# Causal mask of an attention layer moved from TensorE products on the scores to GpSimd selects on the exponentials

### Which function is being tuned?

```python
# x: (16, 512, 128) float32
def attn(x, Wq, Wk, Wv, Wo, gamma, beta):          # H = 16, E = 64
    q, k, v = (einsum('bsd,hde->bhse', x, W) for W in (Wq, Wk, Wv))
    scores = einsum('bhse,bhte->bhst', q, k)
    causal = tril(ones((S, S), bool))
    scores = where(causal, scores / sqrt(E), -inf)
    out = einsum('bhst,bhte->bhse', softmax(scores), v)
    y = x + out.transpose(0, 2, 1, 3).reshape(B, S, H * E) @ Wo
    return (y - mean(y)) * rsqrt(var(y) + 1e-3) * gamma + beta

def ffn(x, gate_w, gate_up_w, down_w):             # 32 experts, top 8
    probs = softmax(x @ gate_w.T)
    top_w, top_idx = top_k(probs, 8);  top_w /= sum(top_w)
    comb = sum(one_hot(top_idx, 32) * top_w[..., None])
    out = 0
    for e in range(32):
        g, u = split(x @ gate_up_w[e].T, 2)
        out += (u * silu(g) @ down_w[e].T) * comb[:, e:e+1]
    return out

x = x + attn(layernorm(x), ...)
x = x + ffn(layernorm(x), ...)
```

### What was edited?

The third product of each block of scores, `ident_b` times `future`, is gone, with both operands and their loading. Instead GpSimd sets the exponentials of future keys to zero in the float32 slot, with two in-place selects per head of 128 x 256 elements each: `mask_far` on two blocks once the first two units of exponentials are there, `mask_near` on two others after the third. `p_high` on ScalarE now waits for both selects. The marks of the chosen experts (`chosen`) and the masked exponentials (`exm`) lie in the PSUM bank `XB`. The lists of calls of all engines are set anew; of them only a part of ScalarE's and GpSimd's is shown.

```diff
-        ident_b = sb("ident_b", [P, P], BF16)
-        future = sb("future", [P, P], BF16)
...
-        logits, dropped, chosen, shifted, ex, exm, comb = (
-            sb(name, [P, C, NE], F32) for name in ("logits", "dropped", "chosen", "shifted", "ex", "exm", "comb"))
+        logits, dropped, shifted, ex, comb = (
+            sb(name, [P, C, NE], F32) for name in ("logits", "dropped", "shifted", "ex", "comb"))
...
+        chosen, exm = (bank[XB][:, at:at + C * NE].rearrange("p (c e) -> p c e", c=C) for at in (P, 2 * P))
...
+        far_masked, masked = sem("far_masked"), sem("masked")
...
-            sp.dma_start(y0[:, 0, :], future_c).then_inc(consts_loaded, 16)
...
                     mm(dst, KA[:, pair, ab, keys], QA[:, pair, ab, t * P:S], True, False)
-                    mm(dst, KB[:, pair, ab, keys], QB[:, pair, ab, t * P:S], False, False)
-                    last = mm(dst[:, 0:P], ident_b[:, :], future[:, :], False, True)
+                    last = mm(dst, KB[:, pair, ab, keys], QB[:, pair, ab, t * P:S], False, True)
                 last.then_inc(score_mm, 1)
...
             def p_high(m, h):
                 slot = h % P_SLOTS
-                act.wait_ge(exp_done, (m * H + h + 1) * UNITS)
+                act.wait_ge(far_masked, m * H + h + 1)
+                act.wait_ge(masked, m * H + h + 1)
                 wait(act, pv_mm, m * H + h - P_SLOTS + 1)
                 copy(p_hi[:, slot, :], p32[:, slot, :]).then_inc(p_hi_done, 1)
...
-            dve.wait_ge(consts_loaded, 64)
-            dve.tensor_copy(ident_b[:, :], ident[:, :]).then_inc(masks_set, 1)
-            dve.tensor_copy(future[:, :], y0[:, 0, :]).then_inc(masks_set, 1)
-            dve.wait_ge(masks_set, 3)
+            dve.wait_ge(consts_loaded, 48)
...
+            def mask_far(m, h):
+                pool.wait_ge(exp_done, (m * H + h) * UNITS + 2)
+                far = p32[:, h % P_SLOTS, 0:1024].rearrange("p (a s) -> p a s", a=2)[:, :, 0:P]
+                pool.affine_select(far, far, pattern=[[0, 2], [1, P]], compare_op=ALU.is_ge, fill=0.0, base=0,
+                                   channel_multiplier=-1).then_inc(far_masked, 1)
+
+            def mask_near(m, h):
+                pool.wait_ge(exp_done, (m * H + h + 1) * UNITS)
+                near = p32[:, h % P_SLOTS, 896:1152].rearrange("p (a s) -> p a s", a=2)
+                pool.affine_select(near, near, pattern=[[0, 2], [1, P]], compare_op=ALU.is_ge, fill=0.0, base=0,
+                                   channel_multiplier=-1).then_inc(masked, 1)
...
@@ ScalarE, of its new list for a sequence n
+                qk_high(n + 1, 8, R1); qk_high(n + 1, 9, R0); exps(n, 12, 0); o_high(n, 4, V); gate_tanh(n - 1, 9, G)
+                exps(n, 12, 1); copy_maxima(n + 1, 1, V); exps(n, 12, 2); gate_tanh(n - 1, 10, G); qk_high(n + 1, 10, R1)
+                p_high(n, 12); exps(n, 13, 0); v_high(n + 1, 0, R0); exps(n, 13, 1); exps(n, 13, 2); qk_high(n + 1, 11, R1)
...
@@ GpSimd, of its new list for a sequence n
+                weigh_unit(n - 1, 8); keep_h(n + 1); mask_far(n, 12); mask_near(n, 12); p_low(n, 11); p_low(n, 12)
+                mask_near(n, 13); mask_far(n, 13); weigh_unit(n - 1, 9); weigh_unit(n - 1, 10); p_low(n, 13)
```

More of the change, by code:

```diff
@@ L215, in wait, with spread_sem @@
                 eng.wait_ge(s, value)
+        def spread_sem(p, j):
+            return comb_spread[j % RING]
         block = ctx.enter_context(nc.Block())
@@ new lines, in _ @@
+            exps(0, 10, 1); copy_maxima(1, 0, V); o_high(0, 3, V); exps(0, 10, 2); p_high(0, 9); qk_high(1, 7, G)
+            qk_high(1, 8, U); exps(0, 11, 0); p_high(0, 10); exps(0, 11, 1); halve_rest(7); exps(0, 11, 2); qk_high(1, 9, R0)
+            v_high(1, 0, R1); o_high(0, 4, V); exps(0, 12, 0); exps(0, 12, 1); qk_high(1, 10, G); copy_maxima(1, 1, V)
+            p_high(0, 11); exps(0, 12, 2); v_high(1, 1, R1); qk_high(1, 11, G); v_high(1, 2, U); qk_high(1, 12, R0)
+            exps(0, 13, 0); exps(0, 13, 1); exps(0, 13, 2); p_high(0, 12); o_high(0, 5, V); qk_high(1, 13, U); p_high(0, 13)
@@ new lines, in _ @@
+            exps(1, 4, 1); copy_maxima(1, 3, V); p_high(1, 3); o_high(1, 0, V); second_apply(0); exps(1, 4, 2)
+            v_high(1, 6, R1); v_high(1, 7, R0); h2_high(0); exps(1, 5, 0); p_high(1, 4); o_high(1, 1, V); exps(1, 5, 1)
+            exps(1, 5, 2); exps(1, 6, 0); gate_tanh(0, 0, G); h_high(2, V); exps(1, 6, 1); p_high(1, 5); qk_high(2, 0, R1)
+            exps(1, 6, 2); gate_tanh(0, 1, G); route(0); qk_high(2, 1, R0); exps(1, 7, 0); p_high(1, 6); exps(1, 7, 1)
+            copy_weights(0); o_high(1, 2, V); exps(1, 7, 2); exps(1, 8, 0); gate_tanh(0, 2, G); p_high(1, 7)
@@ new lines, in _ @@
+            qk_high(2, 2, R1); qk_high(2, 3, R0); gate_tanh(0, 3, G); exps(1, 8, 1); exps(1, 8, 2); exps(1, 9, 0)
+            exps(1, 9, 1); p_high(1, 8); exps(1, 9, 2); gate_tanh(0, 4, G); qk_high(2, 4, R1); qk_high(2, 5, R0)
+            gate_tanh(0, 5, G); copy_maxima(2, 0, V); o_high(1, 3, V); p_high(1, 9); exps(1, 10, 0); gate_tanh(0, 6, G)
+            exps(1, 10, 1); exps(1, 10, 2); exps(1, 11, 0); qk_high(2, 6, R1); qk_high(2, 7, R0); exps(1, 11, 1)
+            p_high(1, 10); exps(1, 11, 2); gate_tanh(0, 7, G); exps(1, 12, 0); exps(1, 12, 1); gate_tanh(0, 8, G)
@@ new lines, in _ @@
+            qk_high(2, 8, R1); qk_high(2, 9, R0); o_high(1, 4, V); exps(1, 12, 2); p_high(1, 11); gate_tanh(0, 9, G)
+            gate_tanh(0, 10, G); qk_high(2, 10, R1); exps(1, 13, 0); p_high(1, 12); qk_high(2, 11, R0); v_high(2, 0, R1)
+            gate_tanh(0, 11, G); copy_maxima(2, 1, V); exps(1, 13, 1); exps(1, 13, 2); p_high(1, 13); exps(1, 14, 0)
+            exps(1, 14, 1); o_high(1, 5, V); gate_tanh(0, 12, G); exps(1, 14, 2); v_high(2, 1, R0); exps(1, 15, 0)
+            input_apply(3); qk_high(2, 12, R1); exps(1, 15, 1); exps(1, 15, 2); gate_tanh(0, 13, G); v_high(2, 2, R0)
@@ new lines, in _ @@
+            gate_tanh(12, 15, G); exps(14, 1, 2); qk_high(14, 14, R1); qk_high(14, 15, R0); o_high(13, 7, V); exps(14, 2, 0)
+            exps(14, 2, 1); p_high(14, 1); exps(14, 2, 2); p_high(14, 2); copy_out(12); exps(14, 3, 0); residual_apply(13)
+            v_high(14, 4, R1); exps(14, 3, 1); copy_maxima(14, 3, V); exps(14, 3, 2); v_high(14, 5, R0); o_high(14, 0, V)
+            exps(14, 4, 0); p_high(14, 3); exps(14, 4, 1); second_apply(13); exps(14, 4, 2); h2_high(13); exps(14, 5, 0)
+            p_high(14, 4); o_high(14, 1, V); route(13); exps(14, 5, 1); v_high(14, 6, R1); gate_tanh(13, 0, G)
@@ new lines, in _ @@
+            v_high(14, 7, R0); exps(14, 5, 2); exps(14, 6, 0); h_high(15, V); p_high(14, 5); exps(14, 6, 1)
+            gate_tanh(13, 1, G); qk_high(15, 0, R1); qk_high(15, 1, R0); copy_weights(13); exps(14, 6, 2); p_high(14, 6)
+            gate_tanh(13, 2, G); exps(14, 7, 0); exps(14, 7, 1); exps(14, 7, 2); o_high(14, 2, V); gate_tanh(13, 3, G)
+            qk_high(15, 2, R1); qk_high(15, 3, R0); exps(14, 8, 0); exps(14, 8, 1); gate_tanh(13, 4, G); p_high(14, 7)
+            gate_tanh(13, 5, G); exps(14, 8, 2); qk_high(15, 4, R1); qk_high(15, 5, R0); exps(14, 9, 0); exps(14, 9, 1)
@@ new lines, in _ @@
+            p_high(14, 8); exps(14, 9, 2); gate_tanh(13, 6, G); copy_maxima(15, 0, V); o_high(14, 3, V); gate_tanh(13, 7, G)
+            exps(14, 10, 0); qk_high(15, 6, R1); exps(14, 10, 1); qk_high(15, 7, R0); p_high(14, 9); exps(14, 10, 2)
+            gate_tanh(13, 8, G); exps(14, 11, 0); p_high(14, 10); exps(14, 11, 1); exps(14, 11, 2); qk_high(15, 8, R1)
+            qk_high(15, 9, R0); gate_tanh(13, 9, G); exps(14, 12, 0); exps(14, 12, 1); p_high(14, 11); o_high(14, 4, V)
+            gate_tanh(13, 10, G); exps(14, 12, 2); exps(14, 13, 0); exps(14, 13, 1); exps(14, 13, 2); qk_high(15, 10, R1)
@@ new lines, in _ @@
+            gate_tanh(13, 14, G); o_high(14, 7, V); exps(15, 2, 0); exps(15, 2, 1); gate_tanh(13, 15, G); p_high(15, 1)
+            exps(15, 2, 2); qk_high(15, 14, R1); qk_high(15, 15, R0); p_high(15, 2); copy_out(13); exps(15, 3, 0)
+            exps(15, 3, 1); residual_apply(14); exps(15, 3, 2); exps(15, 4, 0); exps(15, 4, 1); p_high(15, 3); exps(15, 4, 2)
+            copy_maxima(15, 3, V); v_high(15, 4, R1); o_high(15, 0, V); second_apply(14); v_high(15, 5, R0); h2_high(14)
+            p_high(15, 4); exps(15, 5, 0); exps(15, 5, 1); v_high(15, 6, R1); exps(15, 5, 2); route(14); exps(15, 6, 0)
@@ new lines, in _ @@
+            o_high(15, 1, V); p_high(15, 5); gate_tanh(14, 0, G); exps(15, 6, 1); copy_weights(14); exps(15, 6, 2)
+            exps(15, 7, 0); exps(15, 7, 1); exps(15, 7, 2); p_high(15, 6); gate_tanh(14, 1, G); v_high(15, 7, R0)
+            gate_tanh(14, 2, G); exps(15, 8, 0); exps(15, 8, 1); o_high(15, 2, V); p_high(15, 7); gate_tanh(14, 3, G)
+            exps(15, 8, 2); p_high(15, 8); gate_tanh(14, 4, G); exps(15, 9, 0); exps(15, 9, 1); exps(15, 9, 2)
+            exps(15, 10, 0); gate_tanh(14, 5, G); exps(15, 10, 1); gate_tanh(14, 6, R1); exps(15, 10, 2); p_high(15, 9)
```

(52 more changed lines are left out.)

1006 lines of the change are left out of this document (468 added, 538 removed).

### Where does the old version spend its time?

One profiled execution on the slowest core, in us unless ns is written; L12 is line 12 of the kernel. 1 busy time (PEld: TensorE's weight loads), 2 busy tenths in 40 slices (PEclk: granted clock), 3 DMA queues, 4 the chain that ended last, 5 costly groups with the idle time before them and its releaser, 6 DMA issues.

```text
span 1854.3 us, 49123 instructions
## 1 busy us (share of the span) xinstructions
PE 1773.4 (96%) x17734; PEld 1030.9 (56%) x17734; DVE 1460.7 (79%) x4459; ACT 1318.2 (71%) x2138; POOL 1139.8 (61%) x937
## 2 busy tenths in 40 slices
PE   4899999999999999999999999999999999999978
PEld 1465565555655555555555655555555555555643
DVE  7888878788787877878787787877878778887645
ACT  3788687686867868677686867768677686866742
POOL 2466575765757666575765657566575765656764
PEclk7999999999999999999999999999999999999999
DMA  7353525334263442525334262442526334262313
GB/s 210 72 109 76 137 72 131 95 85 118 59 167 76 111 118 63 143 65 150 93 89 114 62 169 70 115 121 62 140 63 155 88 86 118 54 168 56 85 56 98
DMA packets 180660, 190.94 MB, mean 103 GB/s; under 512 B 22466, under 2 KB 146242, under 8 KB 180162
## 3 DMA queue, kind: packets, MB, share of 16 engines
q1 hardware_dynamic: 180420, 187.80, 40.4%
HBM read 81.28 MB, written 5.24 MB: 47 GB/s over the span
## 4 chain that ended last, share of the span: by engine, by line
PE 79%; ACT 6%; DVE 5%; issue 4%; POOL 2%; DMA 2%; SPq 1%; POOLq 0%; ACTq 0%; DVEq 0%
PE bank_r L322 16%; PE bank_s L322 15%; PE bank_v L322 14%; PE bank_x L322 13%; PE bank_u L322 8%; PE bank_g L322 8%; PE bank_v L331 3%; ACT p L759 3%; POOL p_lo L1346 1%; DMA expert_room<-comb_rows 1%; ACT p_hi L700 1%; ACT bank_x L713 1%; PE bank_v L391 1%; POOL expert_room L1361 1%; DVE expert_room L1097 1%
## 5 line engine op out<-in xcount | busy, mean ns | idle before, releaser
L1346 POOL TENSOR_TENSOR p_lo<-p,p_hi 128x1280 f16<-128x1280 f32 x256 | 670.5, 2620 | 324.9 <-ACT p_hi L700 323.7
L759 ACT ACTIVATE p<-bank_s,back 128x512 f32<-128x512 f32 (+1 forms) x768 | 459.5, 612 | 134.3 <-PE bank_s L322 83.7
L996 DVE CUSTOM_DVE_ANT_0 max_junk<-bank_r,mask 128x384 f16<-128x384 f32 (+2 forms) x965 | 427.3, 484 | 91.3 <-PE bank_r L322 86.7
L1361 POOL TENSOR_TENSOR expert_room<-expert_room 128x512 f32<-128x512 f32 x256 | 324.1, 1273 | 214.1 <-DMA expert_room<-comb_rows 110.3
L322 PE MATMUL bank_s<-score_ops 128*128 128x512 f16 (+3 forms) x2048 | 412.2, 300 | 10.2 <-ACT p L759 7.5
L700 ACT ACTIVATE p_hi<-p 128x1280 f16<-128x1280 f32 x256 | 324.8, 1269 | 16.4 <-PE bank_v L322 14.6
L322 PE MATMUL bank_x<-expert_room,wd 128*128 128x512 f32 x512 | 273.4, 618 | 2.6 <-POOL expert_room L1361 2.5
L794 ACT ACTIVATE th<-bank_g,back 128x512 f32<-128x512 f32 x240 | 164.7, 686 | 143.3 <-PE bank_g L322 133.9
L322 PE MATMUL bank_v<-v_hi,p_hi 128*128 128x65 f16 x2510 | 254.1, 194 | 7.4 <-DVE oT L1014 5.7
L322 PE MATMUL bank_v<-v_lo,p_hi 128*128 128x64 f16 x2510 | 253.8, 193 | 0.0
L322 PE MATMUL bank_v<-v_hi,p_lo 128*128 128x65 f16 x2510 | 253.6, 194 | 0.0
(11 more groups left out here) (198 smaller groups left out, 3060.4 us busy)
## 6 DMA issues: line engine op xcount, KB each, us to landing
score_ops<-nat SPq DMA_DIRECT2D x768, 128.0 KB, 2.5
expert_room<-comb_rows SPq DMA_DIRECT2D x512, 128.0 KB, 3.0
xt<-in_x SPq DMA_DIRECT2D x16, 256.0 KB, 3.3
xb<-in_x SPq DMA_DIRECT2D x16, 256.0 KB, 3.1
out_y<-expert_room SPq DMA_DIRECT2D x16, 256.0 KB, 2.3
expert_room<-in_gate_up SPq DMA_DIRECT2D x1, 2048.0 KB, 10.7
score_ops<-rowmaxT SPq DMA_DIRECT2D x128, 4.0 KB
wd<-in_down SPq DMA_DIRECT2D x1, 1024.0 KB, 12.4
```

Source lines behind the costliest of these rows:

```text
L759: act.activation(p32[:, h % P_SLOTS, at:at + cols], bank[score_bank(h, u)][:, 0:cols], ACT.Exp, scale=back[:, SC_SCORE:SC_SCORE + 1]).then ...
L996: done = dve.tensor_tensor_reduce(max_junk[:, k % 2, at:at + cols], bank[b][:, at:at + cols], mask[:, S - cols:S], 1.0, NEG, ALU.add, ALU. ...
L1346: pool.tensor_tensor(p_lo[:, slot, :], p32[:, slot, :], p_hi[:, slot, :], ALU.subtract).then_inc(p_lo_done, 1)
L1361: pool.tensor_tensor(a32[:, j % RING, :], a32[:, j % RING, :], su[:, j % SU_SLOTS, :], ALU.mult).then_inc(a32_done, 1)
```

### How fast was the old version?

| | before |
|---|---|
| median of 3 runs | 1853.59 us (1853.46 to 1853.94) |
| profiled execution, own time | 1856.08 us |
| its span in the trace | 1854.3 us |
| PE busy | 1773.4 us (96%) |
| DVE busy | 1460.7 us (79%) |
| ACT busy | 1318.2 us (71%) |
| POOL busy | 1139.8 us (61%) |

### What was expected?

The prediction took TensorE to bound the kernel where the change acts. From 1,853.6 us it took 51 for the removed products and added 7 for waits, about 1,810 us, with a range of 1,795 to 1,838 us.

### Did it help?

The kernel now needs 1.5% less time.

| | before | after |
|---|---|---|
| median | 1853.76 us (4 runs) | 1826.04 us (4 runs) |
| lowest to highest | 1853.46 to 1854.30 us | 1822.53 to 1827.27 us |
| ratio, 95% interval | 1 | 0.9847 (0.983 to 0.9864) |
| span of the profiled execution | 1854.3 us | 1824.7 us |

What follows compares the result with a forecast made beforehand.

Steps and rivals of the forecast that it cites:

- A removed product starts 0.05 us ahead of the next matmul, 1,024 of them are 51 us: On TensorE: the third product of each score block, in 16 sequences, 16 heads, 4 blocks; 51 us off the time.
- What leaves TensorE's list there should leave the time.: Score blocks: TensorE, busy 118.71 of 120 us, sets the time, so the removed products' 51 us come off whole.
- as long as the other engines keep up: Condition on TensorE's saving: DVE, ACT and POOL, busy 97.02, 86.69 and 74.01 of 120 us, must not hold it back.
- ScalarE will wait on GpSimd: At p_high: ScalarE waits in order for GpSimd, perhaps in mid p_low; some waits reach TensorE, costing 5 to 10 us.
- A select costs 0.3 to 0.45 us, GpSimd goes to three quarters of the span: On GpSimd: 512 selects add 155 to 230 us to 1,139.8 us of busy time, so it doesn't become the bound.
- The way to the slower side: Selects of 1.2 us or more: GpSimd needs over 1,750 us, total about 1,900 us; chance of slower 0.10.
- The marks in PSUM are worth under 1 us: Experts' marks placed in PSUM, counted together with the dropped constants: under 1 us.

### Why the range held and the point was 16 us too low

**The main cause.** The kernel got 28 us faster (ratio 0.9847, 0.983 to 0.9864) because 1,024 matmuls left a TensorE that was busy for 96% of the time. With these products alone left out, in the old lists and with no mask at all, it got 36 us faster (0.9807, 0.9792 to 0.9822). The 28 us are made up so: the new lists, and the marks in PSUM, with the old product in them and no selects cost 6 us (1.0032, 1.002 to 1.0044); the product taken out of them gave 39 us (0.982, 0.9802 to 0.9838); the two selects per head took back about 5 us (0.9847 with them; the intervals overlap). The 39 us are less than the 57 us of TensorE's time that the products took, and so are the 36 us in the old lists.

**A removed product starts 0.05 us ahead of the next matmul, 1,024 of them are 51 us.** Right in the reading, a little low in the number: the median over 576 of them is 56 ns, so 57 us. The Trainium skill says the same, "TensorE: Matmul & The Clock Gate", section "Wait — 56ns, not 53.3ns?": start to start is the number of columns over 2.4 GHz and some 2.5 ns on top, 55.6 ns for 128 columns. The trace agrees, with 56 ns at a granted clock of 1.00, the 2.4 GHz level.

**"What leaves TensorE's list there should leave the time."** This is the step that failed, and it made the point forecast too low. Of 57 us of pace 36 came off with nothing else changed. In nine steady sequences 32.3 us of pace went and 20.4 us of time; TensorE's idle time rose from 13.1 to 23.2 us. A busy share of 98.9% (118.71 of 120 us) read as if TensorE were the limit at every moment. It wasn't: with its list lighter it came sooner to products whose inputs or banks weren't ready. Its waits for ScalarE's exponentials rose from 4.2 to 10.5 us, 38 of them where there had been 21, and those for GpSimd's work on the experts from 0.8 to 3.8 us. The condition "as long as the other engines keep up" was in the forecast; a price for it without selects was not.

**The order of the calls.** The changed kernel has, besides, two long waits per sequence, 1.6 and 0.7 us, in the 9 us around the norms. They come with the new lists: with the product still in them they were 1.4 and 0.6 us, and TensorE's idle time in those 9 us was 2.04 us, against 0.75 in the old order and 2.32 in the changed kernel. The forecast gave the new order no cost; it was 6 us with the old work. The old order of the calls without the product had 1.09 us there.

**ScalarE will wait on GpSimd, and these waits were given 5 to 10 us.** The size fits the selects (about 5 us, not clear of noise), the place doesn't. In the steady part the selects cost 0.15 us in 982; the part ahead of it took 416.6 us with them and 411.4 without, in one execution of each. The forecast had no term for waits that come without any select, and those are the larger ones: about 21 us in the old lists.

**The range.** Its upper end of 1,838 us wasn't worked out from any term. That it held with a loss of some 20 us unpriced is in part luck, and 6 us of that loss were hidden by a pace read as 50 instead of 56 ns.

**A select costs 0.3 to 0.45 us, GpSimd goes to three quarters of the span.** Right: 0.415 and 0.419 us, 1,333.7 us busy, 73%. The way to the slower side, a select of 1.2 us, was thereby closed. GpSimd had waited 324.9 us ahead of p_low and now waits 175.8.

**The marks in PSUM are worth under 1 us.** Not run alone, and by the trace too small. Before, three of the 16 turnings of the experts' weights made TensorE wait, 4.0 us in all, for a VectorE operation of 128 x 128 that took 2,468 ns in its longest case and 291 ns in the median. With one operand in PSUM it takes 291 ns every time, and TensorE waits for it no more. So the marks may be worth a part of these 4 us.

**What holds TensorE in those 9 us.** The longer wait, 1.6 us, is for a bank into which TensorE turns the heads' outputs and which its next product needs: the calls that empty it, one on ScalarE and one on VectorE, take 0.57 and 0.69 us, one behind the other. In the old order two other products stood between, and 0.4 us were waited. One move of other work into this place doesn't help: the kernel took 1,826.6 us, and the wait had turned into another of 1.4 us. Nor does another bank with VectorE's call moved: 1,828.8 us, and 20.8 us of waits in nine sequences became 19.7 us at one place. VectorE's load isn't it: 153 us less of it gave 1,826.2 us. The shorter wait, for the second norm's output y, stands behind ScalarE's full list: 1.5 us less of the norm's chain on VectorE and GpSimd left both waits as they were, at 1,824.5 us, as ScalarE takes y up in its turn, 0.3 us behind the last input. With ScalarE's two norm applies made from four instructions into one each, 19 us less of its work and a shorter y, this wait went and the kernel took 1,817.2 us (0.9796, 0.9781 to 0.981), 9.5 us less; 119 us less of its copies over the whole kernel gave only 6 us.

**What stays open.** With the merged applies the nine steady sequences got only 3.2 us shorter, of 10.9 us between the profiled executions; what they gave outside these sequences wasn't looked into. In the old lists the loss is spread over many waits, most of them for exponentials; which call of ScalarE's list would have to come sooner wasn't tested. An order that is made anew for the lighter TensorE, in all lists around the norms, wasn't tried.

### What carries over to other kernels?

An engine at 98% busy isn't the limit at every moment: work taken off its list comes back only in part, as it then reaches calls whose inputs or banks aren't ready (here 63% came back in the old order of the calls and 70% in the new one). When a change also reorders the calls, run the new order with the old work, and the old order without the work: the two longest waits here would have been put down to the lighter TensorE, and the new order makes them. A wait that is as long as two hand-offs through one bank isn't shortened by lighter engines, only by other work in between that is ready itself. Work on an engine with idle time ahead of its own main operation is nearly free if the lists place it there: 194 us of selects cost about 5 us.

### What did the runs show of the hardware?

VectorE's small operations with both inputs in SBUF were at times held for as long as a GpSimd operation lasts. The tile of masked exponentials in the kernel before (count, then nanoseconds: least, median, most):

```profile
L1074 DVE TENSOR_TENSOR exm<-ex,chosen x16: 281/292/2556, 169.0 to 1810.6; 128x128 f32<-128x128 f32 x16
L1082 DVE TENSOR_TENSOR comb<-exm,exinv x16: 291/291/2468, 169.8 to 1811.4; 128x128 f32<-128x128 f32 x16
```

And the second of them in the kernel after, with its input in a PSUM bank:

```profile
L1092 DVE TENSOR_TENSOR comb<-bank_x,exinv x16: 291/291/291, 178.4 to 1782.6; 128x128 f32<-128x128 f32 x16
```

One such operation in the kernel before, and one in the kernel after, each beside a p_low of GpSimd (start, duration):

```profile
1616.46 2.62 POOL L1346 TENSOR_TENSOR p_lo<-p,p_hi 128x1280 f16<-128x1280 f32 x1 [1.78 <-ACT p_hi L700]
1616.76 2.47 DVE L1082 TENSOR_TENSOR comb<-exm,exinv 128x128 f32<-128x128 f32 x1
```

```profile
1701.34 2.62 POOL L1352 TENSOR_TENSOR p_lo<-p,p_hi 128x1280 f16<-128x1280 f32 x1 [1.78 <-ACT p_hi L709]
1701.60 0.29 DVE L1092 TENSOR_TENSOR comb<-bank_x,exinv 128x128 f32<-128x128 f32 x1
```

In the kernel before, three of these 32 operations began within a p_low. They took 2.27, 2.47 and 2.56 us and ended some 0.15 us behind it; the other 29, with nothing running on GpSimd, took under 0.3 us. In the kernel after, two of the second kind began within a p_low and took 0.29 us like the rest. The Trainium skill, "SBUF — State Buffer", section "🔬 SBUF: two separate sides", calls the port pair of VectorE and GpSimd "an exclusive lock, not a bandwidth split", which a VectorE operation with two SBUF inputs needs against a GpSimd operation that reads SBUF. The trace agrees with it, by these five cases. What the placement alone is worth wasn't run.

A select of 128 x 256 float32 in place took 0.42 us on GpSimd, about two thirds of the 0.61 us that GpSimd's plain copy of 128 x 512 took in the kernel before.
